# Hidden activations transposed by DMA, and the work around the seam between attention and feed-forward reordered

### Which function is being tuned?

```python
x = x + xattn(layernorm(x), ctx, ctx, mask, Wq, Wk, Wv, Wo)      # ends in out @ Wo
x = x + ffn(layernorm(x))

def ffn(x):
    h = silu(bit_linear(x, w_gate)) * bit_linear(x, w_up)        # [3200, 2048]
    h = ln_weight * h * rsqrt(mean(h * h) + 1e-6)
    return bit_linear(h, w_down)

def bit_linear(x, w):   # x quantised per token: s = 127 / max|x|, round(x * s) / s
    return quant(x) @ ternary(w).T
```

### Which lines change?

The hidden values are transposed by two DMAs a tile, issued by SyncE, straight from `hq_sb` to `hq_t`; the transposes on TensorE and the copies on ScalarE go. SyncE's stream has them ahead of the load of tile i+3 and the store of tile i. The raw Wo now lies where its low part will be, and VectorE subtracts in place; the splits of the high part (ScalarE) and low part (VectorE) are spread over slots 30 and 31. The last denominators and their reciprocals go ahead of tile 0; ScalarE normalises tile 0 one exponential earlier, and the split of attention tile 1 goes later.

```diff
--- before.py
+++ after.py
@@ -220,10 +220,12 @@
         def ffn(name, shape, dt):
             return late.enter_context(nc.sbuf_tensor(name, shape, dt))
 
+        with ExitStack() as early:
+            wo_raw = early.enter_context(nc.sbuf_tensor("wo_raw", [P, HPG, D], F32))
+
+        wo_lo = ffn("wo_lo", [P, HPG, D], F32R)
+        xm_sb = ffn("xm_sb", [P, D], F32)
         x1_sb = ffn("x1_sb", [P, 4, D], F32)
-        wo_raw = x1_sb
-        xm_sb = ffn("xm_sb", [P, D], F32)
-        wo_lo = ffn("wo_lo", [P, HPG, D], F32R)
         wo_hi = ffn("wo_hi", [P, HPG, D], F32R)
         xr_sb = ffn("xr_sb", [P, 2, D], F32)
         x_round = ffn("x_round", [P, D], F32)
@@ -274,7 +276,7 @@
             den_ready inv_ok o_saved norm_done
             f_wo_in f_lnw_in f_woh f_wol f_step f_ath f_atl f_x0 f_x1 f_wo f_x1ok f_stat f_var f_rs f_xn f_amax f_clip
             f_inv f_qx f_gsc f_xn2 f_xq f_xqt f_xqt_put f_gate f_silu f_up f_h f_hw f_sq f_ms f_hr f_hmax f_hclip f_hinv
-            f_hs f_dsc f_hround f_hq f_hqt f_hqt_put f_down f_out f_stored0 f_stored1""".split()
+            f_hs f_dsc f_hround f_hq f_hqt0 f_hqt1 f_down f_out f_stored0 f_stored1""".split()
         s = {n: whole.enter_context(nc.semaphore(n)) for n in names}
 
         block = whole.enter_context(nc.Block())
@@ -444,6 +446,14 @@
                 after(sp, s["f_x1ok"], i - 1)
                 sp.dma_start(xr_sb[:, i % 2, :], x_tok[rows_at(i), :]).then_inc(s[f"f_x{i % 2}"], 16)
 
+            def transpose_hidden(i, half):
+                if not 0 <= i < NTT:
+                    return
+                sp.wait_ge(s["f_hq"], 2 * i + half + 1)
+                after(sp, s["f_down"], i)
+                sp.dma_start(hq_t[:, half * (FB // 2):(half + 1) * (FB // 2), :], hq_sb[:, half * F // 2:(half + 1) * F // 2],
+                             transpose=True).then_inc(s[f"f_hqt{half}"], 16)
+
             def store_tile(i):
                 sp.wait_ge(s["f_out"], i + 1)
                 sp.dma_start(out_tok[rows_at(i), :], out_sb[:, i % 2, :]).then_inc(s[f"f_stored{i % 2}"], 16)
@@ -455,6 +465,8 @@
                          ).then_inc(s["f_lnw_in"], 16)
             load_tile(2)
             for i in range(NTT):
+                transpose_hidden(i, 0)
+                transpose_hidden(i, 1)
                 if i + 3 < NTT:
                     load_tile(i + 3)
                 store_tile(i)
@@ -715,7 +727,7 @@
             bf = [banks[:, n, :].bitcast(BF16) for n in range(8)]
             GATE_AT = (6, 5, 0, 7)
             UP_AT = (2, 4, 5, 2)
-            WO_AT, XT_AT, HT_AT, DOWN_AT = 1, 6, (3, 5), 3
+            WO_AT, XT_AT, DOWN_AT = 1, 6, 3
 
             def project_out(i):
                 if not 0 <= i < NTT:
@@ -757,7 +769,7 @@
                 if q == 0:
                     pe.wait_ge(s["f_xqt_put"], i + 1)
                 elif q == 1:
-                    after(pe, s["f_hqt_put"], 2 * (i - 1))
+                    after(pe, s["f_h"], FQ * (i - 1) + 3)
                 else:
                     after(pe, s["f_silu"], FQ * (i - 1) + q + 1)
                 wide_product(GATE_AT[q], gate_t, q, "f_gate")
@@ -775,24 +787,12 @@
                     after(pe, s["f_h"], (FQ * i, FQ * (i - 1) + 2, 0, FQ * i + 1)[q])
                 wide_product(UP_AT[q], up_t, q, "f_up")
 
-            def transpose_hidden(i, half):
-                if not 0 <= i < NTT:
-                    return
-                pe.wait_ge(s["f_hq"], 2 * i + half + 1)
+            def down(i, half):
+                if not 0 <= i < NTT:
+                    return
+                pe.wait_ge(s[f"f_hqt{half}"], 16 * (i + 1))
                 if half == 0:
                     after(pe, s["f_out"], i)
-                else:
-                    pe.wait_ge(s["f_h"], min(FQ * (i + 1) + 3, FQ * NTT))
-                for c in range(FB // 2):
-                    n = half * (FB // 2) + c
-                    last = nc.tensor.transpose(bf[HT_AT[half]][:, c * P:(c + 1) * P], hq_sb[:, n * P:(n + 1) * P],
-                                               ident_bf[:])
-                last.then_inc(s["f_hqt"], 1)
-
-            def down(i, half):
-                if not 0 <= i < NTT:
-                    return
-                pe.wait_ge(s["f_hqt_put"], 2 * i + half + 1)
                 for c in range(half * FB // 2, (half + 1) * FB // 2):
                     last = nc.tensor.matmul(banks[:, DOWN_AT, :], hq_t[:, c, :], down_t[:, c, :],
                                             start=(c == 0), stop=(c == FB - 1))
@@ -802,17 +802,13 @@
             def tile(i):
                 gate(i, 0)
                 gate(i, 1)
-                if i == 0:
-                    denominators(B - 1)
                 up(i, 0)
                 up(i, 1)
                 gate(i, 2)
                 gate(i, 3)
                 up(i, 2)
-                transpose_hidden(i - 1, 0)
                 up(i, 3)
                 project_out(i + 2)
-                transpose_hidden(i - 1, 1)
                 down(i - 1, 0)
                 transpose_quantised(i + 1)
                 down(i - 1, 1)
@@ -830,6 +826,7 @@
             scores_by_key(B - 1, 1, 2)
             for t in range(NT):
                 weigh_values(B - 1, t)
+            denominators(B - 1)
             transpose_quantised(0)
             for i in range(NTT + 1):
                 tile(i)
@@ -982,20 +979,23 @@
                 put_shift(b - 1, 1)
                 exponentials(b - 1, 0, 2)
                 save_keys(b + 1)
-                if b == B - 2:
-                    split_wo()
                 exponentials(b - 1, 1, 0)
                 save_out(b - 2)
-                if b == B - 1:
-                    split_attn(0)
-                    split_attn(1)
                 exponentials(b - 1, 1, 1)
                 save_values_t(b + 1)
                 put_shift(b, 0)
                 save_ctx(b + 2, 0)
+                if b == B - 2:
+                    split_wo(0)
+                    split_wo(1)
                 exponentials(b - 1, 1, 2)
                 save_ctx(b + 2, 1)
                 save_ctx(b + 2, 2)
+                if b == B - 2:
+                    split_wo(2)
+                    split_wo(3)
+                if b == B - 1:
+                    split_attn(0)
                 exponentials(b, 0, 0)
 
             def lead_in(n):
@@ -1026,15 +1026,14 @@
                 if 1 <= j <= FB:
                     weight_chunk(2, down_t, j - 1)
                 lead_in(j - B + 9)
-            def split_wo():
+            def split_wo(c):
                 act.wait_ge(s["f_wo_in"], 16 * GROUPS)
                 act.wait_ge(s["ctxt_ready"], DB * B)
-                for c in range(HPG):
-                    nc.scalar.copy(wo_hi[:, c, :], wo_raw[:, c, :]).then_inc(s["f_woh"], 1)
+                nc.scalar.copy(wo_hi[:, c, :], wo_raw[:, c, :]).then_inc(s["f_woh"], 1)
 
             bf = [banks[:, n, :].bitcast(BF16) for n in range(8)]
             GATE_AT = (6, 5, 0, 7)
-            XT_AT, HT_AT = 6, (3, 5)
+            XT_AT = 6
 
             def split_attn(i):
                 if not 0 <= i < NTT:
@@ -1085,14 +1084,6 @@
                 after(act, s["f_hq"], 2 * (i - 1) + half + 1)
                 nc.scalar.activation(h_round[:, part], hw_sb[:, part], ACT.Copy, bias=ROUND,
                                      scale=sc[:, i % 4, QH:QH + 1]).then_inc(s["f_hround"], 1)
-
-            def save_hq(i, half):
-                if not 0 <= i < NTT:
-                    return
-                act.wait_ge(s["f_hqt"], 2 * i + half + 1)
-                after(act, s["f_down"], i)
-                nc.scalar.copy(hq_t[:, half * (FB // 2):(half + 1) * (FB // 2), :].rearrange("p c q -> p (c q)"),
-                               bf[HT_AT[half]]).then_inc(s["f_hqt_put"], 1)
 
             def tile(i):
                 silus(i, 0)
@@ -1102,9 +1093,7 @@
                 silus(i, 2)
                 silus(i, 3)
                 squares(i, 0)
-                save_hq(i - 1, 0)
                 squares(i, 1)
-                save_hq(i - 1, 1)
                 split_attn(i + 3)
                 save_xq(i + 1)
                 round_hidden(i, 0)
@@ -1114,11 +1103,12 @@
             exponentials(B - 1, 0, 1)
             put_shift(B - 1, 1)
             exponentials(B - 1, 0, 2)
+            split_attn(1)
             exponentials(B - 1, 1, 0)
             save_out(B - 2)
             exponentials(B - 1, 1, 1)
+            normal_tile(0)
             exponentials(B - 1, 1, 2)
-            normal_tile(0)
             save_out(B - 1)
             split_attn(2)
             save_xq(0)
@@ -1451,16 +1441,18 @@
                 maxima(b, 0, 3)
                 if b == B - 1:
                     scale_steps()
-                    split_wo(0)
-                    split_wo(1)
                 invert(b - 2, 0)
                 maxima(b, 1, 0)
                 invert(b - 2, 1)
                 maxima(b, 1, 1)
                 split_ctx(b + 2, 0)
+                if b == B - 1:
```

(30 more changed lines are left out.)

### What does the profiler show before the change?

How to read it: one execution, slowest core, us unless ns; L and a number is a source line. 1 busy time by engine, 2 the same in 40 slices (tenths; PEclk the granted TensorE clock), 3 DMA queues, 4 the chain that set the end, 5 groups by cost and what they waited for, 6 DMA issues and landing times.

```text
span 1060.1 us, 18013 instructions
## 1 busy us (share of the span) xinstructions
PE 977.5 (92%) x6001; PEld 673.9 (64%) x6038; DVE 850.3 (80%) x1398; ACT 736.3 (69%) x1288; POOL 527.8 (50%) x636
## 2 busy tenths in 40 slices
PE   2569999999999999999999999779999999999997
PEld 2459998767767776776776675335555555555553
DVE  4767874688887888888788887679998898989886
ACT  4586763667777777776777777447777777777775
POOL 0032330254455445445545544747777666777763
PEclk9769999999999999999999999889999999999999
DMA  8955677755555555765555544000111111011100
GB/s 303 330 178 160 220 234 232 204 166 173 175 174 158 179 167 169 203 184 163 167 176 172 171 136 127 34 27 21 41 41 41 41 41 39 22 41 41 40 31 30
DMA packets 73273, 139.14 MB, mean 131 GB/s; under 512 B 8478, under 2 KB 31774, under 8 KB 72958
## 3 DMA queue, kind: packets, MB, share of 16 engines
q1 hardware_dynamic: 73182, 137.99, 41.9%
HBM read 97.99 MB, written 42.43 MB: 132 GB/s over the span
## 4 chain that ended last, share of the span: by engine, by line
PE 84%; ACT 5%; issue 4%; DVE 3%; DMA 2%; SPq 1%; POOL 1%; DVEq 0%; ACTq 0%; POOLq 0%
PE banks L745 16%; PE banks L556 10%; PE banks L595 9%; PE banks L797 7%; PE banks L632 7%; PE banks L619 7%; PE banks L523 7%; PE banks L728 7%; PE banks L549 5%; PE banks L644 2%; PE banks L788 2%; PE banks L483 2%; PE banks L583 1%; ACT v_t L936 1%; PE banks L512 1%
## 5 line engine op out<-in xcount | busy, mean ns | idle before, releaser
L1423 DVE TENSOR_REDUCE neg_max<-banks 100x2 f32<-100x724 f32 x256 | 233.8, 913 | 99.5 <-PE banks L595 96.6
L1168 POOL TENSOR_TENSOR psum<-probs 128x800 f32<-128x800 f32 x64 | 122.7, 1917 | 242.4 <-PE banks L644 222.6
L957 ACT ACTIVATE probs<-banks 128x800 f32<-128x800 f32 (+1 forms) x192 | 161.4, 840 | 78.3 <-PE banks L619 77.6
L1217 POOL TENSOR_TENSOR hw_sb<-h_sb,lnw_sb 128x512 f32<-128x512 f32 x100 | 141.4, 1433 | 40.1 <-DVE h_sb L1561 40.1
L595 PE MATMUL banks<-k_st,q_st 105*100 105x362 f32 x512 | 140.7, 356 | 10.6 <-DVE neg_max L1423 7.9
L1175 POOL TENSOR_TENSOR psum<-psum,probs 128x800 f32<-128x800 f32 x64 | 121.6, 1900 | 13.0 <-ACT probs L957 4.5
L595 PEld LDWEIGHTS banks<-k_st,q_st 105*100 105x100 f32 x512 | 72.6, 167 | 61.8 <-DVE neg_max L1423 36.0
L619 PE MATMUL banks<-q_st,k_st 105*128 105x400 f32 (+1 forms) x384 | 102.6, 349 | 1.7 <-ACT probs L957 1.6
L745 PE MATMUL banks<-gate_t,xq_t 128*128 128x512 bf16 x387 | 95.4, 384 | 5.1 <-DVE rden L1432 2.6
L745 PE MATMUL banks<-up_t,xq_t 128*128 128x512 bf16 x389 | 97.5, 383 | 0.6
L1432 DVE RECIPROCAL rden<-banks 128x100 f32<-128x100 f32 x128 | 97.9, 769 | 0.0
(11 more groups left out here) (171 smaller groups left out, 2155.7 us busy)
## 6 DMA issues: line engine op xcount, KB each, us to landing
k_st<-k_scratch SPq DMA_DIRECT2D x64, 297.0 KB, 3.4
ctx_sb<-in_ctx_dram SPq DMA_DIRECT2D x64, 256.0 KB, 2.9
q_st<-q_scratch SPq DMA_DIRECT2D x64, 250.0 KB, 3.1
k_scratch<-k_hi SPq DMA_DIRECT2D x64, 181.0 KB, 2.8
ctx_sb<-in_ctx_dram SPq DMA_DIRECT2D x32, 210.0 KB, 3.6
q_scratch<-q_hi SPq DMA_DIRECT2D x8, 800.0 KB, 3.7
q_scratch<-q_lo SPq DMA_DIRECT2D x8, 800.0 KB, 6.3
q_st<-q_scratch SPq DMA_DIRECT2D x64, 100.0 KB, 2.2
```

The lines of the kernel that those rows point to most:

```text
L957: nc.scalar.activation(probs[0:k, t, 2 * h * QCOL:2 * (h + 1) * QCOL].rearrange("p (g q) -> p g q", g=2), st_bank[0:k, :, 0:QCOL], ACT.Exp ...
L1168: nc.gpsimd.tensor_tensor(psum2[0:TILE_N[0], part], probs[0:TILE_N[0], 0, part], probs[0:TILE_N[0], 1, part], ALU.add).then_inc(s["psum_ha ...
L1217: nc.gpsimd.tensor_tensor(hw_sb[:, part], h_sb[:, i % 2, part], lnw_sb[:, part], ALU.mult).then_inc(s["f_hw"], 1)
L1423: nc.vector.tensor_reduce(neg_max[0:S, h, :, SHIFT_AT + r], sq_bank[0:S, :, 0:KP], AX_X, ALU.max, negate=True).then_inc(s["max_done"], 1)
```

### How long did it take before?

| what | value |
|---|---|
| median of 3 runs (lowest to highest) | 1061.71 us (1060.29 to 1063.4) |
| the profiled execution, its span | 1061.9 us, 1060.1 us |
| PE busy | 977.5 us (92%) |
| DVE busy | 850.3 us (80%) |
| ACT busy | 736.3 us (69%) |
| POOL busy | 527.8 us (50%) |
| chain that ended last | PE 84%, ACT 5%, issue 4%, DVE 3%, DMA 2% |
| L1094, ACT copies of the transposed halves | 50 of 1007 ns |
| plain DMA loads of 256 KB (`ctx_sb`), issue to landing | 2.9 us (median of 64) |

### What was expected?

TensorE was taken to set the pace of a feed-forward tile, with VectorE binding after the change. 1061.7 less 16 (tiles) and 8 (seam) plus 2.5 (end) made 1040 us; forecast 1041 us, range 1032 to 1062.

### Faster or slower?

The kernel now needs 1.5% less time.

The kernel after takes 1045.94 us (median of 4, 1045.05 to 1047.67), the kernel before 1062.56 us on the same chip: a ratio of 0.9848 (95% interval 0.9825 to 0.9871), or 16.6 us less. The profiled execution has a span of 1044.8 us against 1060.1.

The account below looks back on a forecast made before the run.

Parts of the forecast that it names:

- TensorE bound the tile, and its own time is what was saved: Feed-forward tile: TensorE, busy 14.22 of 14.27 us, sets the pace; the change takes 16 hidden transposes from it.
- VectorE then binds at a little over 13.5 us, a gain of 0.65 us a tile: Feed-forward tile: VectorE's 12.88 us plus about 0.6 us of gaps make 13.5 us or a little more, saving 0.65 us.
- the 1.1 us that I took from their busy times and gaps: Feed-forward tile: the 16 transposes, 0.61 and 0.62 us partly overlapped, take about 1.1 us of TensorE with their gaps.
- The step from a tile to 25 tiles: Feed-forward part: 0.65 us a tile counted as 16 us over 25 tiles.
- The DMA transposes hide behind the other work, but for the last tile: Feed-forward tiles: some 7 us are left for two serial 256 KB transfers; at the kernel's end nothing hides them.
- the case in which it takes over 8 us and the kernel goes to 1095 us: Feed-forward: two transfers in a row exceed the tile, 25 tiles run at 16 us or more; strongest way to slower.
- The seam between attention and feed-forward gives 8 us: End of attention into feed-forward: shorter waits, denominators off the chain and less low clock save 8 us together.
- the wait behind VectorE's splits of Wo: End of attention: TensorE waits 4.14 us for the maxima behind two splits; spread out, about 2.5 us of that goes.
- the 2.58 us of wait for the last reciprocals, 0.9 us of denominators and about 1 us of low clock: Seam: the wait and the denominators leave the chain, and less low clock gives back about 1 us.
- The gap ahead of tile 0: Before the first quantised transposes: 4.45 us shrinks by only 1 us, since the last denominators need GpSimd's last sum at 690.4.
- The end of the kernel loses 2.5 us: Kernel's end: nothing hides the DMA transposes there, so 2.5 us is added.

### Why was the prediction right, and where its terms were off?

**What the measured outcome comes from.** The kernel gained 16.6 us (1062.56 to 1045.94 us). That lies inside the forecast of 1032 to 1062 us, a wide one whose upper end meant no gain at all, and 4.9 us above its point of 1041 us. The main cause is that the 16 transposes of a feed-forward tile left TensorE, which set the pace of that tile: with the DMA transposes alone the kernel took 1050.78 us against 1061.34, and the tile 13.57 us instead of 14.27. With the reordering at the end of attention alone it took 1057.71 us, 3.6 us less than before.

**TensorE bound the tile, and its own time is what was saved: right.** The prediction read this from TensorE's 14.22 busy us in a tile of 14.27. With 16 transposes that nothing reads put back on TensorE, while ScalarE's copies stayed out and the DMA did the real work, the tile went back to 14.27 us (one execution; its 23 tiles took 325.34 us, and 325.35 in the kernel before). The two copies of 1.0 us a tile on ScalarE were off the path.

**VectorE then binds at a little over 13.5 us, a gain of 0.65 us a tile: right in kind, close in size.** The tile took 13.56 us, a gain of 0.71 us. The forecast had added VectorE's 12.88 busy us of before and about 0.6 us of gaps. Neither term held, and they missed to opposite sides: VectorE was busy 13.14 us and its gaps were 0.42 us, so the closeness of the sum is partly luck. That VectorE sets the pace shows in one execution with 1.00 us of its maximum left out: the tile fell to 13.37 us and no further; that is TensorE's own need (busy 13.32). The transposes had cost TensorE 0.90 us, not the 1.1 us that I took from their busy times and gaps, and VectorE took 0.19 us of it back. The step from a tile to 25 tiles was mis-sized: the 23 intervals from tile 1 to tile 24 gave 13.8 us, not 16. The interval into the last tile has no product with Wo. It took 12.34 us before; after, it took 13.53 us, with TensorE idle for 2.31 us of it until VectorE's quantised input came, and this costs 1.19 us.

**The DMA transposes hide behind the other work, but for the last tile: right.** I had no row for such a transfer and set beside it plain ones of 256 KB at 2.9 us. It lands in 2.7 us (median of 50, at most 4.5 us), so the case in which it takes over 8 us and the kernel goes to 1095 us never came near. In a middle tile the first half was issued at 845.13 us and its first product began at 850.75 us, 5.6 us later. The Trainium skill, "DMA: Bandwidth & Descriptors", section "Latency and other measured facts", gives a measured transposing DMA with a non-contiguous middle dimension an effective 261 GB/s; by that the 262,144 bytes would move in 1.0 us, an estimate. The 2.7 us of this case run from issue to landing, and no run here shows the rate by itself.

**The seam between attention and feed-forward gives 8 us: mis-sized, 6.3 us in the profiles.** Three parts, each between the same points of TensorE's timeline in both kernels. From the last transposes of V to the last products with V the time fell from 29.44 to 27.28 us, 2.2 us for 2.5 forecast: the wait behind VectorE's splits of Wo is 1.29 us instead of 4.14. From the quantised transposes of tile 0 to those of tile 1 it fell from 18.10 to 13.25 us. That is 4.85 us, where the 2.58 us of wait for the last reciprocals, 0.9 us of denominators and about 1 us of low clock had been forecast. The gap ahead of tile 0 was forecast to shrink by 1 us. It grew by 0.7 us (6.67 to 7.36 us from the last products with V to the quantised transposes). That step failed: the quantised tile was indeed ready early, at 687.3 us, but the denominators now stand ahead of its transposes in TensorE's order and waited 3.64 us for GpSimd's last sum (done at 689.05 us), and they then took 1.56 us after the idle time where they had taken 0.88 us. The medians show less of the seam than the profiles: with the reordering alone 3.6 us, although the same points gave 6.0 us in its profiled execution, which lost 1.55 us at the end.

**The end of the kernel loses 2.5 us: mis-sized, 4.9 us in the profile.** From the transposes of the last quantised tile to the end it took 29.37 us against 24.46. The prediction had counted only the exposed transfer there, and that explains 1.0 us: from the written half to the first down product it took 2.80 us, against 1.79 us through TensorE and ScalarE (3.80 us in the profiled execution with the DMA transposes alone). The rest is TensorE's granted clock, which was left out of this term. The last 16 products took 5.92 us instead of 3.63 us after TensorE had stood idle 6.03 us. Products after an idle time of 2.31 us, where VectorE was late, ran slow as well: from the last quantised transposes to the written first half of the hidden values it took 17.40 us against 15.80, 1.6 us more. With the DMA transposes alone, where the products after the like wait ran at the full clock, this stretch took 15.71 us. With TensorE kept at work during the last wait, by 104 transposes that nothing reads, the same 16 products took 3.63 us. The Trainium skill, "TensorE: Matmul & The Clock Gate", section "What's actually happening", says that "the default state is throttled, and activity releases the throttle"; this pair of runs agrees, a mean of 0.73 of the full clock over the last 14.8 us without that work and 1.00 over the last 15.4 us with it. It is a pair of single profiled executions, and the loss is not the DMA's alone. With the transposes back on TensorE and the seam changed, the last products took 5.24 us, although the waits ahead of them were those of the kernel before. Why the clock stayed up in the one and not in the other is open.

**The sum.** By the profiles, one execution of each kernel: 13.8 from the tiles, 6.3 from the seam, less 4.9 at the end, makes 15.2 us of the 15.3 us between the spans; the forecast was 16, 8 and 2.5. All three terms missed to the same side, towards too large a gain.

### What carries over to other kernels?

When work is moved off the engine that sets the pace, the gain ends where the second engine's busy time and its small gaps begin; count that first (0.90 us moved, 0.71 us gained). Two DMA transposes of 256 KB were a fair trade for 16 transposes and two copies where some 5 us of other work lay between writing and use, and a poor one in the last tile. In an in-order stream, work that waits for a late producer holds up what is ready behind it: the denominators ahead of tile 0 lengthened that gap by 0.7 us, which their going from inside the tile (part of 4.85 us) more than paid for. Price the clock of whatever follows a wait of TensorE.

### What did the runs show of the hardware?

- A DMA transpose of 128x1024 bf16 inside SBUF occupies SyncE's queue for 1.23 us (1231 to 1355 ns), where a plain store of 256 KB shows 0.34 us, and lands in 2.7 us. The packets of the DMA queue rose by 52,800 (73,182 to 125,982), 1,056 for each of the 50 transfers, so about 248 bytes each on average.
- The DMA share in a tile rose from 0.12 to 0.29. Where 16 transposes that nothing reads held the tile at 14.27 us, the share was 0.27 and VectorE was busy 12.89 us, against 12.88 us in the kernel before.
- VectorE's rounding of 128x512 took 0.72 us in the tile of 14.27 us and 1.08 us in the tile of 13.56 us, its second quantisation 1.12 and 1.32 us. With the DMA transposes and the tile held at 14.27 us they took 0.72 and 1.12 us again. So the DMA transposes do not lengthen them by themselves; the durations differ with how the tile's instructions fall in time. GpSimd's products ran beside them, but whether these are the reason was not tried.
- A wait of 2.17 us of TensorE left the clock up with the DMA transposes alone (the next eight products of 512 columns took 1.89 us). At the same place in the program, one of 2.31 us was followed by eight in 2.88 us in the kernel after, and one of 2.16 us by eight in 3.31 us with the extra work in the last wait. So the length of the wait alone did not decide it.
